# First graph's last state bounced as y, a whole last reset gate, and rests reordered in a gated graph kernel

## The chip, the cores and the metric

One Trainium2 chip; the kernel runs on all 8 of its cores, each on two of the 16 graphs, without talk between them. The metric is device time in microseconds (us) of the slowest core. Before: 132.15 us, the median of 3 runs (131.87 to 132.24).

## The reference

Each graph has 512 nodes with 256 features. Three steps of a gated update run on it, then a residual and a layer norm:

```python
for _ in range(3):
    a = adj @ h                                  # a_in and a_out are equal here
    av = concatenate([a, a])
    z  = sigmoid(av @ w3.T + b3 + h @ u3.T + bu3)
    r  = sigmoid(av @ w4.T + b4 + h @ u3.T + bu3)
    hv = tanh(av @ w5.T + b5 + (r * h) @ u5.T + bu5)
    h  = (1 - z) * h + z * hv
out = layernorm(x + h)                           # over the 256 features, eps 1e-5
```

## The kernel before

A core computes its two graphs alternately, step by step: six *units*, u = 0 to 5, where unit u does step u // 2 of graph u % 2. `G` is 2, `PLAIN` is 3, `LAST` is 5, `K` is 2 (halves of 128 features), `C` is 4 (chunks of 128 nodes), `CH` is 2, and a `half` is 256 of the 512 nodes. States are kept transposed, features on partitions and 512 nodes along the free axis, so a gate is a set of products of 128x128 weights with 512 columns. To keep precision, each operand is split into a head and a rest, and a product is three matmuls: head by head, rest by head, head by rest (the helper `weigh`, lines 513 to 515).

TensorE (PE) does for each unit, in this order: the aggregation with the adjacency (from unit 3 on by seven block products with the state's u3 products, `state_passes`, between them), the reset gate, the candidate's first part, the update gate, and the candidate's part with r * h (`reset_candidate`; from unit 2 on its second output is spread over the next unit's block products). PE executes its instructions in the order written, so each wait stands in front of all that follows.

ScalarE (ACT) makes the sigmoids and tanhs and the heads (rounded copies). VectorE (DVE) makes the rests (`rest`, line 933), r * h, the `kept` part (1 - z) * h, z * v, the new state, its 32x32 block transposes, and sums of blocks. For the next aggregation of a graph, the state must come with nodes on partitions: DVE transposes 32x32 blocks into `v`, SyncE (SP) sends them to a DRAM buffer (`bounce`), and SP and ACT each fetch half of them back into `hn` (`fetch_rows`, line 297). While one graph's state is on that way, PE works on the other graph. Order on each engine is written out by hand; semaphores tie the engines together.

The third unit (u = 2, equal to `G`) is the last one with a plain aggregation. DVE takes there: state, transposes, `adjacency_sums_rest(0)`, `plain_rests` (the `a_rest` that its reset gate needs), `adjacency_sums_rest(1)`, r * h and its rests, `state_rest` (`ht_rest` of the other graph, for the next unit's state products), then sums and rests of the fetched rows, then `keep`.

The last unit (u = 5, graph 1) runs in halves of nodes so that the end can overlap: reset gate, r, rh, head and rest exist once for each half, as do update gate and candidate. Its y = x + h is never formed as a new state: with `xh` = x + h, y = xh + (v - h) * z. The first half's y is made on DVE (`less_h`, `last_by_z`, an addition) and transposed by PE; the second half is transposed and added at once, by PE products with the identity (`turn`, line 658), of `xh` and of (v - h) * z. Graph 0 needs its last state only for its own y: the state comes back through the bounce as `moved` (a view of `hn`), DVE adds it to the rows of x in place (`first_graph_y`, line 1204), measures mean and variance (`bn_stats`, line 1281), POOL makes 1/deviation and offset, ACT normalises (line 904), SP stores. The last graph's four chunks are measured on DVE (lines 1295 and 1300) and normalised by ACT and DVE (lines 915 to 928, 1276).

## Time and profile before

| | us |
|---|---|
| median of 3 runs | 132.15 |
| the profiled execution's own time | 132.35 |
| its span, on core 5, the slowest of 8 (128.4 to 130.3) | 130.3 |
| PE busy | 122.1 (94%), 646 products |
| weight loads busy | 105.1 (81%) |
| DVE busy | 101.5 (78%), 210 instructions |
| ACT busy | 74.1 (57%), 146 instructions |
| POOL busy | 3.9 (3%) |

Times within a trace are us from the span's start. A line such as L513 is a line of the kernel before. A timeline row gives start, length, engine, line, operation, output<-inputs, tile shapes and how many instructions were merged; `[0.51 <-DVE a_rest L933]` means that the engine was idle for 0.51 us before it and that this DVE result ended the idle time. Instructions of one engine overlap in their ends: the next starts before the earlier one's recorded end, so the distance of starts ("pitch") is what an instruction costs in a stream. Names ending in `q` are instructions that issue a DMA, with their queue.

### The profile page before, as it was taken

Reading aid. Unit: us, or ns where it says so; the run is one execution under the profiler, and the core shown is the slowest. Engines: PE = TensorE matmul, PEld = TensorE weight load, DVE = VectorE, ACT = ScalarE, POOL = GpSimd, SP = SyncE. Lnnn points to the kernel's source line nnn. Section 1 sums busy time; section 2 is a strip of 40 time slices with the busy share of each in tenths; the row PEclk is TensorE's granted clock in tenths of the full one; section 3 lists DMA queues with packets and bytes.
Section 4 is the critical chain, followed back from the end, with each engine's and each line's share of the span. In section 5 each row is a group of like instructions: output and inputs, shape, how many; then the busy total and the mean of one; then the engine's idle time right before and its main releaser. Section 6 shows DMA issues by size and latency. Waiting matters only on the chain.

```text
span 130.3 us, 1851 instructions; the slowest of 8 cores (128.4 to 130.3 us)
## 1 busy us (share of the span) xinstructions
PE 122.1 (94%) x646; PEld 105.1 (81%) x646; DVE 101.5 (78%) x210; ACT 74.1 (57%) x146; POOL 3.9 (3%) x12
## 2 busy tenths in 40 slices
PE   6979999999999999899999999999999999999930
PEld 6947877888888888688889888899888898999920
DVE  0539789677969679959979839899579798669991
ACT  4224445949271399253896255986276844566642
POOL 2000000000000000000000000000000000001340
PEclk9999999999999999999999999999999999999997
DMA  4999992000056000550002350003430005600035
GB/s 142 168 313 291 319 292 90 0 0 0 3 161 148 13 8 0 161 161 0 0 0 60 106 161 0 0 0 110 140 72 5 0 3 161 161 5 0 0 131 191
DMA packets 11112, 11.65 MB, mean 89 GB/s; under 512 B 864, under 2 KB 9184, under 8 KB 11104
## 3 DMA queue, kind: packets, MB, share of 16 engines
q1 hardware_dynamic: 9664, 10.23, 26.8%
q10 hardware_dynamic: 1440, 1.31, 3.9%
q8 instruction: 5, 0.08, 0.3%
q14 instruction: 3, 0.02, 0.1%
HBM read 7.87 MB, written 3.67 MB: 89 GB/s over the span
## 4 chain that ended last, share of the span: by engine, by line
PE 73%; DMA 9%; ACT 6%; DVE 4%; issue 2%; POOL 1%; SPq 1%; POOLq 1%; ACTq 0%; DVEq 0%
PE ps_r L507 11%; PE ps_r L513 7%; PE ps_r L514 7%; PE ps_r L515 7%; DMA rows_raw<-in_rows 5%; PE ps_v L514 5%; PE ps_v L513 5%; PE ps_v L515 5%; DMA hn<-bounce 4%; PE ps_x L389 3%; PE ps_agg L446 3%; PE ps_agg L389 3%; PE ps_agg L448 3%; PE ps_agg L456 3%; PE ps_v L574 3%; PE ps_r L519 2%
## 5 line engine op out<-in xcount | busy, mean ns | idle before, releaser
L513 PE MATMUL ps_r<-a_head,w_head 128*128 128x512 f32 (+1 forms) x52 | 18.6, 358 | 0.5 <-DVE a_rest L933 0.5
L514 PE MATMUL ps_r<-a_rest,w_head 128*128 128x512 f32 (+1 forms) x52 | 18.6, 357 | 0.0
L515 PE MATMUL ps_r<-a_head,w_rest 128*128 128x512 f32 (+1 forms) x52 | 18.5, 357 | 0.0
L765 ACT ACTIVATE r<-ps_r,bias 128x512 f32<-128x512 f32 (+1 forms) x14 | 8.7, 627 | 14.1 <-PE ps_r L515 14.1
L1085 DVE TENSOR_TENSOR rh<-r,ht 128x512 f32<-128x512 f32 (+1 forms) x10 | 5.8, 584 | 8.2 <-ACT r L765 8.2
L513 PEld LDWEIGHTS ps_r<-a_head,w_head 128*128 128x128 f32 x52 | 9.8, 189 | 2.4 <-issue 0.9
L515 PEld LDWEIGHTS ps_r<-a_head,w_rest 128*128 128x128 f32 x52 | 9.8, 189 | 1.4
L514 PEld LDWEIGHTS ps_r<-a_rest,w_head 128*128 128x128 f32 x52 | 9.8, 189 | 1.4
L776 ACT ACTIVATE z<-ps_r,bias 128x512 f32<-128x512 f32 (+1 forms) x14 | 8.8, 626 | 2.5 <-PE ps_r L515 2.4
L933 DVE TENSOR_TENSOR rh_rest<-rh,rh_head 128x512 fp32r<-128x512 f32 (+1 forms) x14 | 8.3, 613 | 2.3 <-PE ps_x L389 1.8
L446 PE MATMUL ps_agg<-adj_head,hn_head 128*128 128x256 f32 x36 | 9.4, 284 | 0.0
L507 PE MATMUL ps_r<-ht_head,u_head 128*128 128x512 f32 x24 | 9.4, 392 | 0.0
L507 PE MATMUL ps_r<-ht_head,u_rest 128*128 128x512 f32 x24 | 9.4, 391 | 0.0
L448 PE MATMUL ps_agg<-adj_rest,hn_head 128*128 128x256 f32 x36 | 9.4, 282 | 0.0
L507 PE MATMUL ps_r<-ht_rest,u_head 128*128 128x512 f32 x24 | 9.4, 390 | 0.0
L513 PE MATMUL ps_v<-a_head,w_head 128*128 128x512 f32 (+1 forms) x24 | 8.9, 371 | 0.0
L514 PE MATMUL ps_v<-a_rest,w_head 128*128 128x512 f32 (+1 forms) x24 | 8.9, 371 | 0.0
L515 PE MATMUL ps_v<-a_head,w_rest 128*128 128x512 f32 (+1 forms) x24 | 8.9, 371 | 0.0
L771 ACT CAST rh_head<-rh 128x512 fp32r<-128x512 f32 (+1 forms) x14 | 7.7, 557 | 1.3 <-DVE rh L1085 1.3
L692 ACT ACTIVATE v<-ps_v,bias 128x512 f32<-128x512 f32 x10 | 6.9, 710 | 1.0 <-PE ps_v L574 1.0
L1102 DVE TENSOR_TENSOR v<-v,z 128x512 f32<-128x512 f32 x10 | 6.9, 687 | 0.7 <-ACT v L692 0.6
L446 PEld LDWEIGHTS ps_agg<-adj_head,hn_head 128*128 128x128 f32 x36 | 6.8, 189 | 0.6 <-ACT rh L704 0.3
(154 smaller groups left out, 310.6 us busy)
## 6 DMA issues: line engine op xcount, KB each, us to landing
bounce<-v SPq DMA_DIRECT2D x10, 256.0 KB, 2.6
rows_raw<-in_rows SPq DMA_DIRECT2D x3, 512.0 KB, 8.0
w_raw<-in_w_t SPq DMA_DIRECT2D x3, 512.0 KB, 12.0
hn<-bounce ACTq DMA_DIRECT2D x10, 128.0 KB, 3.4
hn<-bounce SPq DMA_DIRECT2D x10, 128.0 KB, 3.1
xt<-in_x_t SPq DMA_DIRECT2D x2, 512.0 KB, 12.4
u_raw<-in_u_t SPq DMA_DIRECT2D x2, 256.0 KB, 11.3
out<-rows_raw SPq DMA_DIRECT2D x1, 512.0 KB, 3.3
```

Of the source, the lines that this page charges most:

```text
L389: return nc.tensor.matmul(acc[:, k, :].rearrange("p (a n) -> p a n", n=HN), weights, plain(adjacency, c), start=first, stop=last)
L446: nc.tensor.matmul(acc, hn_head[:, h, c, :], adj_head[:, a, c, :], start=c == 0 and not joins, stop=False, skip_group_check=joins)
L448: nc.tensor.matmul(acc, hn_head[:, h, c, :], adj_rest[:, a, c, :], start=False, stop=False, skip_group_check=joins)
L507: nc.tensor.matmul(ps_r[:, o, :], weights[:, k, o * P:(o + 1) * P], state_part[:, graph(u), k, :], start=n % 6 == 0, stop=n % 6 == 5)
L513: nc.tensor.matmul(out_, whole, head[:, k, nodes], start=first, stop=False, skip_group_check=joins)
L514: nc.tensor.matmul(out_, whole, rest[:, k, nodes], start=False, stop=False, skip_group_check=joins)
L515: return nc.tensor.matmul(out_, low, head[:, k, nodes], start=False, stop=last, skip_group_check=joins)
L692: nc.scalar.activation(v[:, o, :], ps_v[:, o, :], ACT.Tanh, bias=bias[:, 2, o:o + 1]).then_inc(v_ready, 1)
L765: nc.scalar.activation(r[:, o, nodes], ps_r[:, o, nodes], ACT.Sigmoid, bias=bias[:, 1, o:o + 1]).then_inc(r_ready, 1)
L771: nc.scalar.copy(rh_head[:, k, nodes], rh[:, k, nodes]).then_inc(rh_head_ready, 1)
L776: nc.scalar.activation(z[:, o, nodes], ps_r[:, o, nodes], ACT.Sigmoid, bias=bias[:, 0, o:o + 1]).then_inc(z_ready, 1)
L933: return nc.vector.tensor_tensor(out_, whole, head.bitcast(F32), ALU.subtract)
```

## The change

Unit 4 adds x of graph 0 to `kept` (`keep_and_x`), so that the state which it makes, and which goes through the bounce, is y itself; `first_graph_y` falls away, the measurement and ACT's normalisation read `moved`, and the result goes to `first_out` (the rows of x). `xh` moves into the slot of graph 1's x and is formed in unit 4 (`new_state_plus_x`). The last unit's reset gate, r, rh, heads and rests are whole. For features of k = 1 in the second half, DVE makes xh - z * h ahead (`xh_less_h_by_z`, into `kept`), PE turns that in place of `xh`, and v * z without `less_h`. PE does the first half's transposes ahead of the last six `reset_candidate` products. ACT takes three of the first graph's normalisations ahead of the second half's first tanh, and both of the last graph's first-half chunks. The last graph's output lies in `hn_sums`. In the third unit `plain_rests` goes ahead of both `adjacency_sums_rest`, and `state_rest` behind the rests of the fetched rows. Cut to its core (the helpers' `nodes` and `half` arguments and the semaphores' names are left out):

```diff
@@ -200,7 +202,7 @@
-        xh = xt[:, 0, :, :]
+        xh = xt[:, 1, :, :]
@@ -284,10 +286,10 @@
-        first_graph = rows_raw[:, :, 0:D].rearrange("p c (m e) -> p c m e", e=E)
+        first_out = rows_raw[:, :, 0:D].rearrange("p c (m e) -> p c m e", e=E)
         moved = hn[:, :, :].rearrange("p q (k c e) -> p c (q k) e", c=C, e=E)
-        last_out = hn[:, :, :].rearrange("p q f -> p (q f)").rearrange("p (c d) -> p c d", d=D)
+        last_out = hn_sums[:, :, :, :].rearrange("p s c n -> p (s c n)").rearrange("p (c d) -> p c d", d=D)
@@ -628,21 +627,24 @@
+            def turn(c, k, part, **group):
+                return nc.tensor.matmul(ps_turned[c][:, k, :], part[:, k, c * P:(c + 1) * P], identity[:, :], **group)
             first, second = half_cols(0), half_cols(1)
             block_aggregation(LAST)
-            reset_gate(LAST, first)
+            reset_gate(LAST)
...
             candidate(LAST, ps_last[0], first)
-            reset_gate(LAST, second, half=1)
             candidate(LAST, ps_last[1], second, range(0, 1))
-            update_gate(LAST, first, reads=K)
+            update_gate(LAST, first)
             reset_candidate(LAST, ps_last[0], first)
...
             candidate(LAST, ps_last[1], second, range(1, K * K))
-            reset_candidate(LAST, ps_last[1], second, half=1)
+            reset_candidate(LAST, ps_last[1], second, outputs=range(1))
@@ -652,18 +654,20 @@
                                         identity[:, :]).then_inc(turned, 1)
-            def turn(c, k, part, **group):
-                return nc.tensor.matmul(ps_turned[c][:, k, :], part[:, k, c * P:(c + 1) * P], identity[:, :], **group)
-            pe.wait_ge(z_ready, 2 * LAST + 2 * K)
-            pe.wait_ge(v_ready, 2 * LAST + K)
+            reset_candidate(LAST, ps_last[1], second, outputs=range(1, K))
             pe.wait_ge(xh_ready, K)
             for k in range(K):
+                kept_part = kept if k == 1 else xh
+                pe.wait_ge(z_ready, 2 * LAST + K + k + 1)
+                if k == 1:
+                    pe.wait_ge(last_kept_ready, 1)
                 for c in range(CH, C):
-                    turn(c, k, xh, start=True, stop=False)
+                    turn(c, k, kept_part, start=True, stop=False)
             for k in range(K):
@@ -884,13 +888,11 @@
             gathers(LAST)
             fetch_second_rows(LAST)
-            for half in range(HALVES):
-                for o in range(K):
-                    reset_gate(LAST, o, half_cols(half), half)
-                for k in range(K):
-                    reset_head(LAST, k, half_cols(half), half)
+            for o in range(K):
+                reset_gate(LAST, o)
+            for k in range(K):
+                reset_head(LAST, k)
             for o in range(K):
@@ -900,20 +902,20 @@
                 for c in chunks:
-                    normalised = rows_raw[:, c, 0:D]
-                    nc.scalar.activation(normalised, normalised, ACT.Identity, bias=offset[:, 0, c:c + 1],
+                    nc.scalar.activation(first_out[:, c], moved[:, c], ACT.Identity, bias=offset[:, 0, c:c + 1],
                                          scale=rstd[:, 0, c:c + 1]).then_inc(out_ready, 1)
+            act.wait_ge(offset_ready, 1)
+            normalise_first(range(3))
             last_candidate(1, range(1))
-            act.wait_ge(offset_ready, 1)
-            normalise_first(range(1))
+            normalise_first(range(3, C))
             last_candidate(1, range(1, K))
-            normalise_first(range(1, C))
             act.wait_ge(offset_ready, 2)
-            nc.scalar.activation(last_rows(0), ps_turned[0], ACT.Identity, bias=offset[:, 1, 0:1],
-                                 scale=rstd[:, 1, 0:1]).then_inc(last_ready[0], 1)
+            for c in range(CH):
+                nc.scalar.activation(last_rows(c), ps_turned[c], ACT.Identity, bias=offset[:, 1, c:c + 1],
+                                     scale=rstd[:, 1, c:c + 1]).then_inc(last_ready[0], 1)
@@ -1079,21 +1081,28 @@
...
+            def keep_and_x(u, k):
+                dve.wait_ge(zbar_ready, 2 * u + k + 1)
+                nc.vector.tensor_tensor(kept[:, k, :], zbar[:, k, :], state(u)[:, k, :], ALU.mult).then_inc(kept_alone, 1)
+                dve.wait_ge(kept_alone, k + 1)
+                nc.vector.tensor_tensor(kept[:, k, :], kept[:, k, :], xt[:, 0, k, :], ALU.add).then_inc(kept_ready, 1)
@@ -1162,9 +1171,9 @@
                 if u >= G:
-                    adjacency_sums_rest(0)
                     plain_rests(u)
-                    adjacency_sums_rest(1)
+                    for part in range(2):
+                        adjacency_sums_rest(part)
@@ -1173,36 +1182,36 @@
                         state_rest(u, 1 - graph(u), k)
+                    if u == LAST - 1:
+                        for k in range(K):
+                            new_state_plus_x(k)
                 reset_state(u, 0)
...
                     reset_rest(u, k)
-                if u < PLAIN:
+                if u < G:
                     for k in range(K):
                         state_rest(u, 1 - graph(u), k)
-                if u < G:
                     adjacency_sums_of_quarters()
-                if u + 1 < PLAIN:
                     plain_rows_rests(u)
...
                     rows_ahead_rests(u)
-                for k in range(K):
-                    keep(u, k)
+                if u == G:
+                    for k in range(K):
+                        state_rest(u, 1 - graph(u), k)
+                for k in range(K):
+                    if u == LAST - 1:
+                        keep_and_x(u, k)
+                    else:
+                        keep(u, k)
...
                 nc.vector.tensor_tensor(xh[:, k, :], xt[:, 1, k, :], ht[:, 1, k, :], ALU.add).then_inc(xh_ready, 1)
-            def first_graph_y(half):
-                chunks = slice(half * CH, (half + 1) * CH)
-                dve.wait_ge(hn_sent, 16 * Q * LAST)
-                nc.vector.tensor_tensor(first_graph[:, chunks], first_graph[:, chunks], moved[:, chunks], ALU.add
-                                        ).then_inc(first_y_ready, 1)
@@ -1214,29 +1223,33 @@
-                dve.wait_ge(last_less_h, K * half + k + 1)
+                if (half, k) == (1, 1):
+                    dve.wait_ge(v_ready, 2 * LAST + 2 * K)
+                else:
+                    dve.wait_ge(last_less_h, K * half + k + 1)
                 dve.wait_ge(z_ready, 2 * LAST + K * half + k + 1)
                 nc.vector.tensor_tensor(v[:, k, cols], v[:, k, cols], z[:, k, cols], ALU.mult).then_inc(last_times_z, 1)
+            def xh_less_h_by_z():
+                k, cols = 1, half_cols(1)
+                dve.wait_ge(z_ready, 2 * LAST + 2 * K)
+                nc.vector.tensor_tensor(kept[:, k, cols], z[:, k, cols], state(LAST)[:, k, cols], ALU.mult
+                                        ).then_inc(last_h_times_z, 1)
+                dve.wait_ge(last_h_times_z, 1)
+                dve.wait_ge(xh_ready, K)
+                nc.vector.tensor_tensor(kept[:, k, cols], xh[:, k, cols], kept[:, k, cols], ALU.subtract
+                                        ).then_inc(last_kept_ready, 1)
...
                 for k in range(K):
-                    new_state_plus_x(k)
-                for k in range(K):
-                    reset_state(u, k, half_cols(0), 0)
-                for k in range(K):
-                    reset_rest(u, k, half_cols(0), 0)
-                for k in range(K):
-                    reset_state(u, k, half_cols(1), 1)
-                first_graph_y(0)
-                for k in range(K):
-                    reset_rest(u, k, half_cols(1), 1)
-                first_graph_y(1)
-                for half in range(HALVES):
-                    dve.wait_ge(first_y_ready, half + 1)
-                    measure_first(half)
+                    reset_state(u, k)
+                for k in range(K):
+                    reset_rest(u, k)
+                measure_first()
@@ -1258,29 +1271,30 @@
-                for k in range(K):
-                    less_h(1, k)
-                    last_by_z(1, k)
+                xh_less_h_by_z()
                 for c in range(CH):
                     measure(c)
+                less_h(1, 0)
+                last_by_z(1, 0)
                 moments(0)
+                last_by_z(1, 1)
                 for k in range(K):
...
-                for half in range(HALVES):
-                    c = half * CH + 1 - half
-                    dve.wait_ge(last_rstd_ready, half + 1)
-                    nc.vector.tensor_scalar(last_rows(c), ps_turned[c], mean_var[:, 1, c, 0:1], rstd[:, 1, c:c + 1],
-                                            ALU.subtract, ALU.mult).then_inc(last_ready[half], 1)
-            def measure_first(half):
-                for c in range(half * CH, (half + 1) * CH):
-                    last = nc.vector.bn_stats(stats[:, 0, c, :], rows_raw[:, c, 0:D])
-                if half == HALVES - 1:
-                    last.then_inc(stats_ready, 1)
+                c = CH
+                dve.wait_ge(last_rstd_ready, 2)
+                nc.vector.tensor_scalar(last_rows(c), ps_turned[c], mean_var[:, 1, c, 0:1], rstd[:, 1, c:c + 1],
+                                        ALU.subtract, ALU.mult).then_inc(last_ready[1], 1)
+            def measure_first():
+                dve.wait_ge(hn_sent, 16 * Q * LAST)
+                for c in range(C):
+                    last = nc.vector.bn_stats(stats[:, 0, c, :], moved[:, c])
+                last.then_inc(stats_ready, 1)
```

## Rows read from the trace of the kernel before

**Rows 1.** list of cores: span and mean granted clock of each core

```profile
core 0: 130.0 us, clock 0.991
...
core 5: 130.3 us, clock 0.995
```

**Rows 2.** timeline of PE, core 5 (start, us, what, [idle <-releaser]): third, fourth unit

```profile
54.33 0.47 PE L513 MATMUL ps_r<-a_head,w_head 128*128 128x512 f32 x1 [0.51 <-DVE a_rest L933]
...
66.77 0.40 PE L507 MATMUL ps_r<-ht_head,u_head 128*128 128x512 f32 x1
```

**Rows 3.** windows view, core 0: length, busy us (instructions) of each engine, clock, DMA

```profile
52.00:54.40 2.40, 2.40 (x13) 1.97 (x12) 2.40 (x4) 1.27 (x3) 0.00 (x0) 1.00 0.77 205
```

**Rows 4.** timeline of DVE, core 5, in the third unit

```profile
52.39 1.18 DVE L933 TENSOR_TENSOR adj_rest<-adj_sums,adj_head 128x1024 fp32r<-128x1024 f32 x1
53.50 1.28 DVE L933 TENSOR_TENSOR a_rest<-ps_agg,a_head 128x512 fp32r<-128x512 f32 x2
...
60.07 1.29 DVE L933 TENSOR_TENSOR ht_rest<-ht,ht_head 128x512 fp32r<-128x512 f32 x2
```

**Rows 5.** waits of PE's weight loads, core 0: us in total, times, longest

```profile
PEld ps_agg L446 <- ACT rh L704: 0.3, 1, 0.3
```

**Rows 6.** timeline of ACT, core 0, from third to fourth unit

```profile
62.20 1.14 ACT L749 CAST hn_head<-hn_sums 128x512 fp32r<-128x512 f32 x2 [1.81 <-DVE hn_sums L982]
```

**Rows 7.** timeline of PE, core 5, at the end

```profile
122.29 0.60 PE L653 MATMUL ps_x<-identity,v 128*128 128x128 f32 x4
...
124.06 0.49 PE L658 MATMUL ps_r<-identity,v 128*128 128x128 f32 x2
```

**Rows 8.** timeline of ACT, core 5, in the last unit

```profile
110.62 0.84 ACTq L297 DMA_DIRECT2D hn<-bounce  x2
...
121.76 0.47 ACT L864 ACTIVATE v<-ps_agg,bias 128x256 f32<-128x256 f32 x1 [1.32 <-PE ps_agg L515]
...
122.99 1.57 ACT L904 ACTIVATE rows_raw<-rows_raw,offset,rstd 128x256 f32<-128x256 f32 x3
...
127.28 0.51 ACT L928 ACTIVATE hn<-hn,rstd 128x256 f32<-128x256 f32 x1
```

**Rows 9.** windows view, core 5: first half's reset gate, fifth unit's, row landing

```profile
110.77:112.20 1.43, 1.43 (x13) 1.43 (x12) 0.85 (x3) 0.47 (x1) 0.00 (x0) 1.00 0.31 64
92.10:94.82 2.72, 2.72 (x13) 2.25 (x12) 1.28 (x3) 0.69 (x1) 0.00 (x0) 1.00 0.52 136
114.00:114.50 0.50, 0.50 (x7) 0.50 (x6) 0.24 (x1) 0.00 (x0) 0.00 (x0) 1.00 0.00 0
```

**Rows 10.** timeline of DVE, core 5, from fifth to last unit

```profile
94.39 0.69 DVE L1085 TENSOR_TENSOR rh<-r,ht 128x512 f32<-128x512 f32 x1 [1.44 <-ACT r L765]
...
96.36 1.47 DVE L933 TENSOR_TENSOR rh_rest<-rh,rh_head 128x512 fp32r<-128x512 f32 x2
...
102.49 0.69 DVE L1096 TENSOR_TENSOR kept<-zbar,ht 128x512 f32<-128x512 f32 x1 [0.47 <-ACT zbar L781]
103.37 0.69 DVE L1102 TENSOR_TENSOR v<-v,z 128x512 f32<-128x512 f32 x1 [0.19 <-ACT v L692]
...
109.31 0.42 DVE L933 TENSOR_TENSOR a_rest<-ps_agg,a_head 128x256 fp32r<-128x256 f32 x1 [0.38 <-ACT a_head L714]
```

**Rows 11.** timeline of DVE, core 5, at the end

```profile
118.01 1.40 DVE L1281 BATCH_NORM_STATS2 stats<-rows_raw 128x6 f32<-128x256 f32 x4
...
120.01 0.75 DVE L1211 TENSOR_TENSOR v<-v,ht 128x256 f32<-128x256 f32 x2
...
122.27 0.42 DVE L1211 TENSOR_TENSOR v<-v,ht 128x256 f32<-128x256 f32 x1 [0.17 <-ACT v L864]
122.73 0.42 DVE L1219 TENSOR_TENSOR v<-v,z 128x256 f32<-128x256 f32 x1
...
125.68 0.28 DVE L1300 BATCH_NORM_STATS2 last_stats<-ps_v 128x6 f32<-128x128 f32 x1
```

**Rows 12.** timeline of POOL, core 5, at the end

```profile
121.45 0.37 POOL L363 TENSOR_TENSOR offset<-less_mean,rstd 128x4 f32<-128x4 f32 x1
```

45 lines of the change are left out of this document (22 added, 23 removed).

## Prediction

> **What bounds the kernel now.** I read the list of cores first. The time belongs to the slowest of eight cores, and in this execution that is core 5, closely followed by core 0 [rows 1]. The profiled execution took 132.35 us for a span of 130.3, so 2.05 us lie outside the span; the median of the runs shown is 132.15, 0.2 below it. The page then says that TensorE (PE) is busy for 94% of the span, so a saving must remove PE work, remove a PE wait, or shorten the stretch after PE's last product. Three places that the change touches come out of the waits of PE and of the end of the chain.
>
> First, core 5's PE stands 0.51 us before the third unit's reset gate, waiting for VectorE's (DVE's) `a_rest` [rows 2]. Core 0 has no such gap: PE is busy for all of 2.40 us there [rows 3]. So this is the stall of the slowest core, not of all. The reader is to see its cause on DVE: `adj_rest`, 1.18 us long, runs ahead of the `a_rest` pair [rows 4].
>
> Second, a wait of 0.3 us before the fourth unit's third block product, on ScalarE's (ACT's) copy `rh` [rows 5]. The waits of all eight cores have this row. ACT is late there because it first stood 1.81 us for DVE's `hn_sums` [rows 6], and everything behind on its queue, that copy among it, came later; DVE was then on the `ht_rest` pair, on core 5 1.29 us long [rows 4].
>
> Third, the end. PE reaches the transposes of the first half at 122.29 [rows 7] and the last normalising step ends at 127.28 + 0.51 = 127.79 [rows 8]. In between DVE is nearly without a pause, so there the length of DVE's list counts. All moments of the last unit are given below as T + x, with T = 110.77, where its reset gate starts on PE [rows 9].
>
> **The change part by part.**
>
> *Third unit's rests.* `a_rest` moves ahead of `adj_rest`, so it is ready about 1.1 us earlier, more than the 0.51 (up to some 0.8 with PE's slow first products behind the stall). Core 5's stall goes. Behind it, the `ht_rest` pair moves behind the `hn_sums` and `hn_rest` steps: two passes, pitch 0.61 each (a pair lasts 1.28, one 0.67), so `hn_sums` start 1.2 us earlier and ACT with them. The 0.3 us goes on every core: the row needs only 0.3 of the 1.2. What is late next is PE itself, since the `tanh` ahead of that copy waits for PE's products. The moved `ht_rest` ended at 61.4; behind four sums (two pitches of 0.33, two of 0.46) and three rests (0.6 each) it ends near 64.8, an estimate from these pitches. PE asks for it with the fourth unit's first state product at 66.77 [rows 2], or 66.0 without the stall: over 1 us of cover. If that cover were gone, PE would stall one for one.
>
> *Fifth unit, additions on DVE.* `new_state_plus_x` (two passes, 1.29 with the last one whole, by [rows 4]) goes in front of `rh`, where DVE stood 1.44 us waiting for ACT [rows 10]: hidden, cover 0.15 us. `keep_and_x` adds two passes behind the two `kept`. The idle time there is 0.47 + 0.19 [rows 10]. Chain: `kept` starts 101.33 (102.49 less 0.47 and 0.69), its dependent add 0.73 later, second `kept` 0.61, its add 0.73, `times_z` 0.61: 104.01 instead of 103.37, so DVE enters the last unit 0.64 us late. What hides it: DVE stood 0.38 us at 109.31 for ACT [rows 10], and the `a_rest` behind that end near 110.4, after the change at 110.7; PE wants the second pair only three products into the reset gate, at T + 0.68 = 111.45. Nothing on PE.
>
> The transposed blocks are late by the same 0.64, so the bounce is too, on SP's queue and on ACT's. On ACT the row fetch (110.62, 0.84 us [rows 8]) stands ahead of the first reset gate: it would end at 112.10. The first sigmoid is due at T + 1.56 = 112.33 (pattern of the fifth unit, whose `rh` starts 2.29 us after its gate: 94.39 less 92.10 [rows 9, 10]). Cover 0.23 us. The rows have landed by 114.00 now, when the DMA engines go quiet [rows 9], so by T + 3.9 after the change.
>
> *Whole reset gate.* 24 products of 256 columns take 2 x 1.43 = 2.87 us, 12 of 512 take 2.72 [rows 9]: 0.15 us less PE work. In the narrow form the weight loads fill the whole window (PEld 1.43 of 1.43), in the wide one 2.25 of 2.72. The Trainium skill ("TensorE: Matmul & The Clock Gate", Back-to-back issue gap) gives an isolated gap of N/2.4 + 2.5 ns; an estimate from it is 2.62 against 2.59 us, a gain of 0.03 only. I keep the rows' 0.15.
>
> But whole width makes the chain r, `rh`, head, rest longer before anything can use it. In the fifth unit's pattern it ends at 96.36 + 1.47 = 97.83, which is T + 5.73 [rows 10]. PE asks for the first rest after the gate and 27 products of 0.12 (12 of the candidate's first half, 3 of its second, 12 of the update gate): 2.72 + 3.24 = T + 5.96, and for the second three products later, T + 6.32. Cover 0.59.
>
> *The end.* DVE no longer forms y of the first graph there (two passes of 512, 1.3 us) but still measures it. Four `bn_stats` start at T + 5.73 in place of 118.01 = T + 7.24. From that start to the offset's end on POOL it was 121.45 + 0.37 - 118.01 = 3.81 us [rows 11, 12], so offsets are ready at T + 9.54; and 2.0 us to `less_h` (118.01 to 120.01), so T + 7.73. A sigmoid or tanh of 256 columns is ready 0.66 us after its products: the 90th product of the old order ends its turn at T + 10.80 = 121.57, the tanh starts at 121.76 and takes 0.47 [rows 8]. Three pairs of passes at pitch 0.33, with one short wait for the second tanh (products end T + 7.40, ready T + 8.06), end the first half's y at T + 9.9. PE gets to the transposes after the gate and 66 products (39 up to the first half's end, 27 of the second), 2.72 + 66 x 0.12 = T + 10.64, so it does not wait, with 0.7 to spare. Four transposes take 0.44 (0.60 for four with the last one's tail, [rows 7]); the last six products end at T + 11.80.
>
> ACT, after the second half's z (products end T + 8.84, ready T + 9.50), takes three normalisations at pitch 0.49 (three in 1.57 [rows 8]) from T + 9.58, so the tanh starts at T + 11.05 instead of 121.76 = T + 10.99: no gain from the earlier products, and DVE needs it (ready T + 11.52) only at T + 11.86, after `xh_less_h_by_z` and two `measure` steps. Cover 0.34. Then a dependent `less_h`, `last_by_z` (0.46 + 0.42), the moments (0.47), and `last_by_z` of the last quarter without a `less_h` before it, from T + 13.13 to T + 13.55. Two turns on PE behind it (0.06 + 0.49 + 0.22 [rows 7]) let the last `measure_features` start at T + 14.35; before, it started at 125.68 = T + 14.91, because `measure` and moments stood behind the last product with z. Less 0.05 for the step that now waits on the very last turn: 0.5 us, of which 0.15 is the whole gate's.
>
> A dependent DVE step has pitch 0.46 (122.27 to 122.73), independent ones 0.33 (0.75 for two) [rows 11]. The Trainium skill ("VectorE: DVE Perf Modes", The DRAIN you can't avoid) measured chains with and without a semaphore as equal; by it the pitch would be 0.33 throughout and the end some 0.13 shorter. The rows disagree, and the sum stays with them.
>
> Not in the trace: `bn_stats` and ACT's normalisation on `moved`, with runs of 32 elements. Nearest is the old y addition that read the same view; it is hidden among passes of the usual length. Bounds: -0.1 to +0.4 us for the four; I take 0. Turns of `kept` in place of `xh`: the same instruction, 0.
>
> **Sum.** Every core: 0.3 + 0.5 = 0.8. Core 5 also 0.5 to 0.8, which leaves it at 130.3 - 1.45 = 128.85. Core 0 then sets the end: 130.0 - 0.8 = 129.2, with 2.05 around it 131.25. Against the profiled 132.35 that is 1.1 less. The median of before is 0.2 below that execution and I do not know that its slowest core had the stall, so between 0.8 and 1.1 off 132.15: **131.2 us**.
>
> **The rivals.** (a) *The end gives nothing*: offsets come 0.85 us later than I work out (`bn_stats` slower on the strided view, POOL later), the three normalisations push the tanh, and DVE waits there. For it: cover is only 0.34. Against: landing is early. Only 0.3 per core and core 5's stall go: 129.7 + 2.05 = 131.75, down to no difference on the median.
>
> (b) *The whole gate turns against us, slower than before*: the bounce comes late, and on ACT's queue the row fetch stands in front of the first whole sigmoid. Price: every microsecond beyond the covers (0.23 on ACT, then 0.34 at the tanh) goes through r, rest, measurement and offset to the end. It decides from a fetch 0.57 us later than I expect; to cancel the 1.1 gain takes 1.67, to be slower by 0.4 some 2.1: **132.55**. Against it: with 0.64 added, the landing still leaves 1.9 us before the measurement. The Trainium skill ("Perfetto Trace Analysis", Optimizing Scalar/DVE Operations) says that breaking up instructions may let work finish sooner where these engines cause bubbles; this undoes such a split. The rows speak against harm: 0.59 cover.
>
> (c) *The stall was the time*: the slowest core of the median run had it and the others are well behind, so all of 0.8 + 0.75 counts: **130.6**. (d) *The reorder does not do what it says*: ACT's `a_head` is what PE waits for in the third unit, or `ht_rest` behind the other rests is asked for too early; then 0.5 us for the end alone: 131.65.
>
> **How the numbers follow.** Forecast 0.50, (c) 0.12, (a) 0.18, (b) 0.09, (d) 0.11. The range reaches from (c) with its bound, 130.5, to (a) without the stall, 131.95; (b) is left out. A measurement here can tell about 0.3%, or 0.4 us, from no change. Faster by more than that (below 131.75): the forecast, (c), half of (a), two thirds of (d), 0.78 together, less some for costs that I did not see: 0.74. Within: 0.17. Slower: 0.09.
>
> **What would show it.** Core 5's PE row with 0.5 behind `a_rest` is gone, and on all cores the weight load's 0.3 behind `rh`; `times_z` of the last unit some 0.6 late against PE with no PE gap behind it; the reset gate in 2.72; first sigmoid at T + 1.56; offset ready near T + 9.5; PE at the transposes without a wait; last feature step near T + 14.35. Wrong if DVE stands before `less_h` of the second half, if PE waits for `last_y_ready`, or if the cores keep their order and distance.

## The result and the profile after

The changed kernel takes **130.94 us** (median of 6 runs, 130.41 to 131.54) against 132.09 (6 runs, 131.87 to 132.30): ratio 0.9898, 95% interval 0.9867 to 0.993, so 0.9 to 1.8 us less. The forecast was 131.2. The profiled execution took 130.41 us for a span of 128.6.

The list of cores, after (span, mean granted clock), beside [rows 1]. Core 5, the slowest of the profiled execution before, now ends 0.2 us ahead of the slowest two:

```profile
core 0: 128.6 us, clock 0.991
...
core 5: 128.4 us, clock 0.997
core 6: 126.6 us, clock 0.992
core 7: 128.6 us, clock 0.997
```

The page's busy times after (us, share of the span, instructions) say little: PE, DVE and ACT are within 0.5 us of before.

```profile
PE 122.4 (95%) x634; PEld 104.9 (82%) x634; DVE 101.0 (79%) x206; ACT 74.1 (58%) x143; POOL 3.9 (3%) x12
```

To say where the time went, I cut every core's span at the starts of the six reset gates on PE (T is the last of them), which the timeline of PE gives. What follows ACT's last step is the stores:

| us | before | after |
|---|---|---|
| second to third gate | 19.04, core 5 19.71 | 19.04 on all |
| third to fourth | 18.98 to 19.01, core 5 19.10 | 18.69 to 18.70, core 0 18.78 |
| fourth to fifth, fifth to last | 18.66 to 18.68 each | the same |
| T to the first half's transposes on PE | 11.51 or 11.52 | 10.63 or 10.64 |
| T to the end of ACT's last step | 17.01 or 17.02 | 16.39 or 16.40 |
| from there to the end of the span | 2.49 to 2.86 | 2.48 to 2.80 |

So each core gained 0.63 at the end, and seven of the eight gained 0.30 in the third unit; core 0, whose fetched rows landed late there, gained 0.21. Core 5 also gained its stall of 0.67. Core 0 shows what a single pair of profiles can hide: its span fell by 1.4, of which 0.51 lies ahead of its second gate (35.07 against 34.56), where nothing was changed. The first gate starts at 17.2 to 19.5 us on the cores of these runs, whatever the kernel, and core 6's short 126.6 is such an early start (17.19). The cut leaves that out.

The span is not all of the time. What a run takes beyond the span of its slowest core was 2.04 to 2.16 us in 47 runs of the kernel before and of the two kernels below that share its end, and 1.74 to 1.86 in 35 runs of the changed kernel and of those that share its whole last gate. In the six runs of the result the slowest span has a median of 129.15 and the rest one of 1.80; the 33 runs of the kernel before in the longer series below have 130.0 or 130.1, and 2.08. So of the 1.15 us, about 0.9 lie inside the span, and nearly 0.3 outside it, where the cut and the traces show nothing.

PE, core 5, at the third gate: no idle time before it, where [rows 2] had 0.51.

```profile
53.52 0.39 PE L515 MATMUL ps_r<-a_head,w_head 128*128 128x512 f32 x1
```

DVE, core 5, in the third unit: `a_rest` ahead of the adjacency's rests, `ht_rest` last, the reverse of [rows 4].

```profile
51.72 1.25 DVE L935 TENSOR_TENSOR a_rest<-ps_agg,a_head 128x512 fp32r<-128x512 f32 x2
52.89 2.34 DVE L935 TENSOR_TENSOR adj_rest<-adj_sums,adj_head 128x1024 fp32r<-128x1024 f32 x2
...
59.18 0.42 DVE L976 TENSOR_TENSOR hn_sums<-hn 128x256 f32<-128x256 f32 x1
...
62.59 1.29 DVE L935 TENSOR_TENSOR ht_rest<-ht,ht_head 128x512 fp32r<-128x512 f32 x2
```

The last unit on core 0, T = 109.72. First ACT, beside [rows 8]:

```profile
109.96 0.84 ACTq L299 DMA_DIRECT2D hn<-bounce  x2
111.28 0.69 ACT L769 ACTIVATE r<-ps_r,bias 128x512 f32<-128x512 f32 x1 [2.44 <-PE ps_r L517]
...
119.12 1.58 ACT L905 ACTIVATE rows_raw<-hn,offset,rstd 128x256 f32<-128x256 f32 x3
120.60 0.46 ACT L868 ACTIVATE v<-ps_agg,bias 128x256 f32<-128x256 f32 x1
...
124.11 1.02 ACT L917 ACTIVATE hn_sums<-ps_x,offset,rstd 128x256 f32<-128x256 f32 x2 [1.94 <-POOL offset L365]
125.02 0.47 ACT L925 ACTIVATE hn_sums<-ps_v,less_mean 128x256 f32<-128x256 f32 x1
125.60 0.51 ACT L930 ACTIVATE hn_sums<-hn_sums,rstd 128x256 f32<-128x256 f32 x1
```

DVE, beside [rows 11]. The four `bn_stats` on the strided `moved` take the same 1.40 us as on the rows before; then, at 120.88, DVE stands 0.49 us for PE's transposes; from there to the last feature step (the last `last_stats` row, where a quarter of 128 features is measured) there is no gap over 0.18.

```profile
113.96 1.46 DVE L935 TENSOR_TENSOR rh_rest<-rh,rh_head 128x512 fp32r<-128x512 f32 x2
115.34 1.40 DVE L1296 BATCH_NORM_STATS2 stats<-hn 128x6 f32<-128x256 f32 x4
...
118.83 0.77 DVE L1272 TENSOR_TENSOR v<-v,xt 128x256 f32<-128x256 f32 x2
...
120.88 0.76 DVE L1309 BATCH_NORM_STATS2 stats<-ps_x 128x6 f32<-128x256 f32 x2 [0.49 <-PE ps_x L655]
121.56 0.41 DVE L1220 TENSOR_TENSOR v<-v,ht 128x256 f32<-128x256 f32 x1
122.00 0.42 DVE L1231 TENSOR_TENSOR v<-v,z 128x256 f32<-128x256 f32 x1
122.34 0.24 DVE L1322 BATCH_NORM_AGGREGATE mean_var<-stats 128x2 f32<-128x6 f32 x2
...
122.76 0.42 DVE L1231 TENSOR_TENSOR v<-v,z 128x256 f32<-128x256 f32 x1
...
123.98 0.30 DVE L1314 BATCH_NORM_STATS2 last_stats<-ps_v 128x6 f32<-128x128 f32 x1
...
125.54 0.54 DVE L1289 TENSOR_SCALAR hn_sums<-ps_r,mean_var,rstd 128x256 f32<-128x256 f32 x1 [0.74 <-POOL rstd L362]
```

PE's transposes and POOL's offset and last 1/deviation (`rstd`), beside [rows 7] and [rows 12]:

```profile
120.35 0.60 PE L655 MATMUL ps_x<-identity,v 128*128 128x128 f32 x4
```

```profile
118.78 0.20 POOL L365 TENSOR_TENSOR offset<-less_mean,rstd 128x4 f32<-128x4 f32 x1
...
124.81 0.69 POOL L362 TENSOR_TENSOR rstd<-var_eps,minus_half 128x2 f32<-128x2 f32 x1 [0.73 <-DVE var_eps L1301]
```

### The profile page after: what moved, and what is told of

Read it like the earlier page. It is cut to its first block, busy times and chain, and to the rows that moved or that the text cites. A ratio compares the mean times of both kernels' runs of the same rounds, so it can differ in the third digit from the quotient of the medians.

```text
span 128.6 us, 1820 instructions; the slowest of 8 cores (126.6 to 128.6 us)
## 1 busy us (share of the span) xinstructions
PE 122.4 (95%) x634; PEld 104.9 (82%) x634; DVE 101.0 (79%) x206; ACT 74.1 (58%) x143; POOL 3.9 (3%) x12
## 4 chain that ended last, share of the span: by engine, by line
PE 87%; DMA 5%; DVE 2%; issue 1%; POOL 1%; SPq 1%; POOLq 1%; ACT 0%; ACTq 0%
PE ps_r L509 13%; PE ps_r L517 8%; PE ps_r L515 8%; PE ps_r L516 8%; PE ps_agg L391 8%; PE ps_v L517 7%; PE ps_v L515 7%; PE ps_v L516 7%; DMA rows_raw<-in_rows 5%; PE ps_x L391 4%; PE ps_agg L448 3%; PE ps_agg L450 3%; PE ps_agg L458 3%; PE ps_v L573 3%; PE ps_r L521 2%
## 5 line engine op out<-in xcount | busy, mean ns | idle before, releaser
L516 PE MATMUL ps_r<-a_rest,w_head 128*128 128x512 f32 (+1 forms) x48 | 17.8, 372 | 0.0
L515 PE MATMUL ps_r<-a_head,w_head 128*128 128x512 f32 (+1 forms) x48 | 17.8, 372 | 0.0
L769 ACT ACTIVATE r<-ps_r,bias 128x512 f32<-128x512 f32 x12 | 8.1, 687 | 13.4 <-PE ps_r L517 13.4
L1087 DVE TENSOR_TENSOR rh<-r,ht 128x512 f32<-128x512 f32 x8 | 5.4, 691 | 8.3 <-ACT r L769 8.3
L516 PEld LDWEIGHTS ps_r<-a_rest,w_head 128*128 128x128 f32 x48 | 9.1, 189 | 1.6
L517 PEld LDWEIGHTS ps_r<-a_head,w_rest 128*128 128x128 f32 x48 | 9.0, 188 | 1.6
L935 DVE TENSOR_TENSOR rh_rest<-rh,rh_head 128x512 fp32r<-128x512 f32 x12 | 8.1, 689 | 2.2 <-PE ps_x L391 1.8
L775 ACT CAST rh_head<-rh 128x512 fp32r<-128x512 f32 x12 | 7.3, 619 | 1.2 <-DVE rh L1087 1.2
L450 PEld LDWEIGHTS ps_agg<-adj_rest,hn_head 128*128 128x128 f32 x36 | 6.8, 189 | 0.6
L458 PE MATMUL ps_agg<-adj_head,hn_rest 128*128 128x256 f32 x36 | 7.2, 280 | 0.0
## 6 DMA issues: line engine op xcount, KB each, us to landing
u_raw<-in_u_t SPq DMA_DIRECT2D x2, 256.0 KB, 11.2
```

The source lines that it names most:

```text
L450: nc.tensor.matmul(acc, hn_head[:, h, c, :], adj_rest[:, a, c, :], start=False, stop=False, skip_group_check=joins)
L458: last = nc.tensor.matmul(acc, hn_rest[:, h, c, :], adj_head[:, a, c, :], start=False, stop=c == CH - 1, skip_group_check=joins)
L515: nc.tensor.matmul(out_, whole, head[:, k, nodes], start=first, stop=False, skip_group_check=joins)
L516: nc.tensor.matmul(out_, whole, rest[:, k, nodes], start=False, stop=False, skip_group_check=joins)
L517: return nc.tensor.matmul(out_, low, head[:, k, nodes], start=False, stop=last, skip_group_check=joins)
L769: nc.scalar.activation(r[:, o, :], ps_r[:, o, :], ACT.Sigmoid, bias=bias[:, 1, o:o + 1]).then_inc(r_ready, 1)
```

## The experiments

Below, "gate to gate", "transposes" and "last step" are the distances of the table above: from T to PE's first transpose, and from T to the end of ACT's last step. They repeat to 0.03 us over cores, but for the few places named. A "cover" is how much later a step can come before anything waits for it. Times of a whole run scatter by some tenths, in part through the start; where the time of a single run is given, I draw nothing from it.

**The third unit alone.** `rests_only` is the kernel before with the new order of the rests and nothing else; `no_rests` is the changed kernel with the old order; `a_rest_only` is the kernel before with `plain_rests` moved ahead and `ht_rest` left.

```diff
-                    adjacency_sums_rest(0)
                     plain_rests(u)
-                    adjacency_sums_rest(1)
+                    for part in range(2):
+                        adjacency_sums_rest(part)
```

> The kernel before with the third unit's rests reordered and nothing else. My theory: on every core the third unit's reset gate to the fourth's takes 18.69 us on PE (18.99 before), no core waits before the third unit's reset gate, and the last reset gate to the last ScalarE step stays 17.02. Time 0.3 us below before, to 0.9 where the slowest core had the stall: 131.2 to 131.8. Rival, the reorder does nothing because another wait takes its place: 18.99 stays, and the time is that of before.

> The changed kernel with the third unit's rests put back in the old order. My theory: third gate to fourth 18.99 us on every core, on a core whose rows land late also a wait of some 0.5 before the third gate; the last reset gate to the last ScalarE step 16.39 as in the changed kernel. Time 0.6 to 0.7 us below before, some 131.4. Rival, the end gives nothing to the median and all of the gain is the third unit's stall: the time of before, 132.1.

> The kernel before with a_rest ahead of both adjacency rests in the third unit, and state_rest left where it was. My theory: second gate to third 19.04 us on every core, no wait for a_rest before the third gate, but third gate to fourth still 18.99, as ScalarE still waits some 1.8 us for hn_sums. Rival, the copy was late because of the a_rest order: 18.69 to 18.8.

`rests_only`: 131.61 against 132.17 us, ratio 0.9961 (0.9935 to 0.9987); third to fourth gate 18.69 or 18.70 on all cores, last step 17.01 or 17.02 as before. `no_rests`: 131.13, ratio 0.9921 (0.9893 to 0.9949); last step 16.39 or 16.40, third to fourth gate 18.99 to 19.10, and on four of eight cores the stall is back (second to third gate 19.08 to 19.46). Two rows of `no_rests`, PE and the weight loads of core 2 (the idle time in such a PE row is 0.16 less than the gate's delay, here 0.42 and in [rows 2] 0.67, as the recorded end of the product before it lies that much behind the usual pitch):

```profile
53.76 0.47 PE L515 MATMUL ps_r<-a_head,w_head 128*128 128x512 f32 x1 [0.26 <-DVE a_rest L935]
```

```profile
PEld ps_agg L448 <- ACT rh L708: 0.4, 1, 0.4
```

`a_rest_only` (one run, 131.89): 19.04 on all cores, but third to fourth still 18.98 to 19.01. So the 0.3 comes from the other move, `ht_rest` behind the fetched rows' rests. That `plain_rests` takes the stall, this run alone doesn't show, nor does `rests_only`: in the old order a core stalls only where its fetched rows land late. DVE then stands before `hn_rest`, ahead of all that leads to `a_rest`; on core 5 of the kernel before and core 2 of `no_rests`:

```profile
45.13 1.30 DVE L933 TENSOR_TENSOR hn_rest<-hn,hn_head 128x512 fp32r<-128x512 f32 x2 [1.07 <-ACT hn_head L759]
```

```profile
44.57 1.29 DVE L935 TENSOR_TENSOR hn_rest<-hn,hn_head 128x512 fp32r<-128x512 f32 x2 [0.82 <-ACT hn_head L763]
```

The stalls are 0.67 and 0.42, and on the other three cores 0.04, 0.21 and 0.26 for waits of 0.44, 0.60 and 0.66: on all five the stall is the wait less 0.40, and the other eleven cores with the old order wait 0.24 or less. In the two runs named the longest wait is 0.41, so they would hardly have stalled in either order. But of the 96 core profiles with the new order of `a_rest` (12 kernels), 16 have waits of 0.45 to 1.20, and none has a stall: this shows the move's worth. The two halves of the change are also independent: the places that one moves don't move with the other.

**One part of the end undone at a time.** `split_gate` has the last reset gate, sigmoids, `rh`, heads and rests in halves again; `late_transposes` puts the four transposes behind the last six products; `y_on_dve` adds y on DVE into the rows of x, measures and normalises from there, with the plain `keep` in the fifth unit; `less_h_back` turns `xh` and forms `less_h` for the last quarter again.

```diff
 split_gate
-            for o in range(K):
-                reset_gate(LAST, o)
+            for half in range(HALVES):
+                for o in range(K):
+                    reset_gate(LAST, o, half_cols(half), half)
 late_transposes
-            reset_candidate(LAST, ps_last[1], second, outputs=range(1))
+            reset_candidate(LAST, ps_last[1], second)
 y_on_dve
+                    nc.vector.tensor_tensor(first_out[:, chunks], first_out[:, chunks], moved[:, chunks], ALU.add)
 less_h_back
-                xh_less_h_by_z()
                 ...
                 moments(0)
+                less_h(1, 1)
                 last_by_z(1, 1)
```

> The changed kernel with the last unit's reset gate (products, sigmoids, rh, rests) in two halves again. Marks on every core, from the start of that gate: changed kernel 10.63 us to the first half's transposes on PE, 16.39 to the last normalising step on ACT. My theory (the whole gate gives back 0.15 of PE work, and costs nothing because its longer chain has cover): transposes at 10.78, last step 16.5 to 16.6; eight more DVE and ACT instructions of half width also make the first graph's measurement start later. Rival (the whole gate costs as much by its longer chain as it saves): transposes at 10.63 or earlier, last step at 16.39 or earlier. Time by the theory 0.15 us above the changed kernel.

> The changed kernel with the first half's four transposes put behind the last six products of the second half's candidate, as before; all else changed. Theory (the end is DVE's list, which stands for the transposes before it measures): transposes at 11.35 from the gate in place of 10.63, last normalising step at 17.1 in place of 16.39, so this place alone is worth as much as the whole end. Rival (the place is worth nothing, since PE does the same work either way and the last turns end at the same moment): last step at 16.4.

> The changed kernel, but the first graph's y is added on DVE from the bounced state and the rows, two passes of 512 ahead of its measurement, as before; the fifth unit's additions of x go, the row normalisation reads the sums. Theory: DVE's list is 1.3 us longer ahead of the first half's y, of which the covers (0.7 at the transposes, 0.5 at the measurement) hide a part: PE waits some 0.5 us at the transposes, which start at 11.2 from the gate, the offset is ready at 10.5, the last normalising step comes 0.8 to 0.9 later, at 17.2 to 17.3. Rival (the additions were hidden and the bounce as y is worth nothing): 16.4 to 16.5. In the fifth unit DVE enters the last unit 0.64 us earlier than in the changed kernel, and no PE product moves by that.

> The changed kernel with the last quarter's old form: xh is turned for it, and v less h is formed on DVE after the first half's moments, so one dependent DVE step more ahead of its turn. Theory: last normalising step 0.4 us later (16.8 from the gate), transposes unmoved at 10.63. Rival (the last quarter is not what ends last): 16.4.

| | transposes | last step | above the changed kernel | one run, us |
|---|---|---|---|---|
| changed kernel | 10.63 | 16.39 | | 130.41 |
| split_gate | 10.80 | 16.66 | 0.27 | 131.16 |
| late_transposes | 11.35 | 17.11 | 0.72 | 131.28 |
| y_on_dve | 10.73 | 17.23 | 0.84 | 131.23 |
| less_h_back | 10.63 | 16.85 | 0.46 | 130.81 |

Each part is needed, and together the four losses (2.29) are 3.6 times the gain of 0.63. `late_transposes` and `y_on_dve` even end later than the kernel before (17.02). So an undo doesn't give a part's share of the gain; it shows which chain comes forward when the part is missing. Two of the four went another way than I had written. `y_on_dve` has no 0.5 us at the transposes (10.73, not 11.2), and yet ends where I said: DVE stands for the tanh instead. `split_gate` loses 0.27, more than PE's 0.17 and more than I had written (0.1 to 0.2). The rows name the same place in both, DVE's step behind the second half's first tanh. In `split_gate` its cause lies far ahead: ACT and DVE stand for the second half of the gate (core 0, T = 109.85), which PE does behind twelve products of the candidate:

```profile
113.65 0.47 ACT L773 ACTIVATE r<-ps_r,bias 128x256 f32<-128x256 f32 x1 [0.79 <-PE ps_r L517]
```

```profile
114.16 0.42 DVE L1092 TENSOR_TENSOR rh<-r,ht 128x256 f32<-128x256 f32 x1 [0.84 <-ACT r L773]
```

`y_on_dve`, core 0 (T = 109.73), DVE:

```profile
115.36 1.29 DVE L1295 TENSOR_TENSOR rows_raw<-rows_raw,hn 128x512 f32<-128x512 f32 x2
...
122.39 0.42 DVE L1218 TENSOR_TENSOR v<-v,ht 128x256 f32<-128x256 f32 x1 [0.27 <-ACT v L869]
```

`late_transposes`, core 0, DVE: the wait for the transposes, 0.49 in the changed kernel, is 1.21, and the whole 0.72 goes through to the end.

```profile
121.52 0.76 DVE L1308 BATCH_NORM_STATS2 stats<-ps_x 128x6 f32<-128x256 f32 x2 [1.21 <-PE ps_x L655]
```

**The covers measured.** `measure_later1` and `measure_later3` put one and three (`range(3)`) additions of 512 columns, whose result nothing reads, in front of the first graph's measurement. `four_norms` puts all four of that graph's normalisations ahead of the tanh.

```diff
+                for n in range(1):
+                    nc.vector.tensor_tensor(spare[:, n, :], xt[:, 0, 0, :], xt[:, 0, 1, :], ALU.add)
                 measure_first()
```

```diff
-            normalise_first(range(3))
+            normalise_first(range(C))
             last_candidate(1, range(1))
-            normalise_first(range(3, C))
```

> The changed kernel with one unused addition of 512 columns on DVE (about 0.61 us) ahead of the first graph's measurement; nothing else differs. It measures the covers that the forecast rests on. Theory from the changed kernel's rows (first half's y ends 0.75 us ahead of PE's transposes, DVE stands 0.49 us before the measurement, the tanh is ready 0.4 us before DVE asks for it): transposes unmoved at 10.63 from the gate, last normalising step 0.1 to 0.2 us later, 16.5 to 16.6. Rival (DVE's list is what ends last throughout, no cover): 17.0.

> The changed kernel with three such unused additions (1.83 us) ahead of the first graph's measurement. Theory: covers of 0.5 to 0.6 us used up, the rest one for one: transposes at 11.7, PE stands about 1.0 us there, last normalising step 1.2 to 1.4 us later, 17.6 to 17.8. Rival (the measurement is far from the chain that ends last): under 0.5 later.

> The changed kernel with all four normalisations of the first graph's rows on ACT ahead of the second half's first tanh, in place of three. It measures the cover at that tanh (0.34 us in the forecast). Theory: tanh at 11.4 from the gate in place of 10.88, its output ready at 11.85, when DVE is just done with the measurement; last step 0 to 0.15 later, at 16.4 to 16.55. Rival (the tanh is what DVE stands for): 0.5 later, 16.9.

`measure_later1` (one run, 131.22): transposes 10.63, last step 16.62 to 16.65. `measure_later3` (132.46; its slowest core also lost 0.84 in the third unit, of which below): transposes 11.33, last step 17.83. `four_norms` (130.76): 10.63 and 16.43 or 16.44, but 16.66 to 16.68 on cores 3 and 6. All three moved the tanh of the second half; the table puts that shift beside the shift of DVE's step behind it (core 0; core 2 and core 3 of `four_norms`), both against the changed kernel's T + 10.88 and T + 11.84 on its core 0:

| | tanh later by | DVE's step later by | difference |
|---|---|---|---|
| four_norms, core 2 | 0.49 | 0.02 | 0.47 |
| four_norms, core 3 | 0.74 | 0.27 | 0.47 |
| measure_later1 | 0.68 | 0.21 | 0.47 |
| split_gate | 0.73 | 0.25 | 0.48 |
| y_on_dve | 1.29 | 0.82 | 0.47 |
| measure_later3 | 1.89 | 1.42 | 0.47 |

Five kernels give one cover: **0.47 us** between the tanh and DVE's need of it. Past it every hundredth goes to DVE one for one, and to the last step within 0.03. The changed kernel itself has one of two values: on its cores 3, 4 and 6 the tanh starts at T + 11.12 or 11.13, so 0.23 of the cover is left there, and DVE's step is at T + 11.84 all the same. The rows for one of the six, `measure_later3` on core 0 (T = 109.19), PE, ACT and DVE; PE stands 0.55 at the transposes, DVE 0.26 for the tanh:

```profile
120.52 0.68 PE L656 MATMUL ps_x<-identity,v 128*128 128x128 f32 x4 [0.55 <-DVE v L1275]
```

```profile
120.47 1.59 ACT L906 ACTIVATE rows_raw<-hn,offset,rstd 128x256 f32<-128x256 f32 x3 [1.77 <-POOL offset L366]
121.96 0.45 ACT L869 ACTIVATE v<-ps_agg,bias 128x256 f32<-128x256 f32 x1
```

```profile
122.45 0.43 DVE L1221 TENSOR_TENSOR v<-v,ht 128x256 f32<-128x256 f32 x1 [0.26 <-ACT v L869]
```

The cover at the transposes comes out of the same kernels. In `measure_later3` the first addition of y starts at T + 10.77 and PE at T + 11.33, 0.56 later; in `y_on_dve` it is T + 10.17 and T + 10.73, again 0.56. In the changed kernel that addition starts at 118.83, T + 9.11, so PE could start at T + 9.67 and comes at T + 10.63: cover 0.96.

**The tail.** In the changed kernel two chains reach ACT's last step together: its own shift (the row less its mean) ends at 125.02 + 0.47 = 125.49, POOL's second 1/deviation at 124.81 + 0.69 = 125.50. `moments_behind` puts the last quarter's product ahead of the first half's moments, so that the second 1/deviation comes earlier. `tail_shared` adds that DVE, idle there, writes one of the two rows that ACT writes behind the first offset.

```diff
 moments_behind, tail_shared
-                moments(0)
                 last_by_z(1, 1)
+                moments(0)
 tail_shared (ACT, then DVE)
-            for c in range(CH):
+            for c in range(1, CH):
...
-                c = CH
-                dve.wait_ge(last_rstd_ready, 2)
+                for half in range(HALVES):
+                    c = CH * half
+                    dve.wait_ge(last_rstd_ready, half + 1)
```

> The changed kernel with the last product with z ahead of the first half's moments on VectorE. My theory is that at the end VectorE's list before that product, and then PE's two turns behind it, set the time: the product starts at T + 12.62 instead of 13.04, the moments lie beside the turns, and the last ScalarE step ends near T + 16.1 instead of 16.39, so 0.25 to 0.3 us less than the changed kernel. Rival, POOL or the stores set the end: T + 16.39 stays, or the first half's store moves the end later by 0.1.

> Meant to beat both kernels. The kernel with the last quarter's product ahead of the moments brought the second rstd 0.3 us forward, but its last step came 0.09 late: ACT writes two rows of the first half behind the first offset, then shifts and scales its own last row, and that queue ended last. Here DVE, which stands idle until the second rstd, writes the first of those rows. Theory (two chains were level there, ACT's queue and POOL's second rstd): ACT's scale starts as the second rstd is there, at 15.5 from the gate, last step ends near 16.05, 0.3 to 0.4 earlier than in the changed kernel; time 0.3 us below it. Rival (the first offset or DVE's own row is late and holds the last step): 16.4 or later.

`moments_behind`: 130.74 us, ratio 0.9885 (0.9843 to 0.9927), not to be told from the changed kernel by time; last step 16.48 or 16.49, 0.09 later. My theory missed. Its rows (core 0, T = 109.86) tell why: POOL's 1/deviation is there at 125.34, T + 15.48 instead of T + 15.78, but the first offset comes later, ACT's two rows with it, and ACT's shift ends only at 125.80.

```profile
124.65 0.69 POOL L362 TENSOR_TENSOR rstd<-var_eps,minus_half 128x2 f32<-128x2 f32 x1 [0.27 <-DVE var_eps L1301]
```

```profile
124.41 1.02 ACT L917 ACTIVATE hn_sums<-ps_x,offset,rstd 128x256 f32<-128x256 f32 x2 [2.10 <-POOL offset L365]
125.33 0.47 ACT L925 ACTIVATE hn_sums<-ps_v,less_mean 128x256 f32<-128x256 f32 x1
125.83 0.51 ACT L930 ACTIVATE hn_sums<-hn_sums,rstd 128x256 f32<-128x256 f32 x1
```

`tail_shared`: 130.44 us (6 runs), ratio 0.9883 (0.9858 to 0.9907); last step 16.09 on all cores. ACT and DVE, core 0 (T = 109.63): with one row less, ACT's shift ends at 125.11, level again with POOL's 1/deviation, and ACT's last step starts 0.30 earlier.

```profile
124.19 0.56 ACT L917 ACTIVATE hn_sums<-ps_x,offset,rstd 128x256 f32<-128x256 f32 x1 [2.10 <-POOL offset L365]
124.65 0.46 ACT L925 ACTIVATE hn_sums<-ps_v,less_mean 128x256 f32<-128x256 f32 x1
125.21 0.51 ACT L930 ACTIVATE hn_sums<-hn_sums,rstd 128x256 f32<-128x256 f32 x1
```

```profile
124.32 0.54 DVE L1289 TENSOR_SCALAR hn_sums<-ps_x,mean_var,rstd 128x256 f32<-128x256 f32 x1
125.16 0.54 DVE L1289 TENSOR_SCALAR hn_sums<-ps_r,mean_var,rstd 128x256 f32<-128x256 f32 x1 [0.29 <-POOL rstd L362]
```

So there is a version whose end is 0.30 us shorter than the changed kernel's on every core. The time of the whole kernel says as much as its interval does: it beats the kernel before, while against the changed kernel the two intervals overlap.

## Why the prediction held, and where its steps were off

**Third unit.** Right in the main. The 0.3 behind ACT's copy `rh` went on seven cores of the profile (0.30 by the cut); the stall, put at 0.5 to 0.8, was 0.67. One step was wrong: what is late next was said to be PE itself, but on core 0 it is the landing of the fetched rows, and 0.09 of the 0.3 stayed. That the slowest core would be another one then came out too, but the 128.6 of core 0 was not reached by the forecast's terms alone: its own gains, 0.21 and 0.63, lead to 129.1, and 0.51 came from an earlier start.

**The time outside the span.** The sum carried 2.05 us over from the kernel before without a reason. The runs show 1.80, and this is most of what the forecast was off: its slowest span of 129.2 stands against a median of 129.15, its 131.2 against 130.94. That the span came out so close is in part luck, as the gain at the end was too small and that of core 0 in the third unit too large. Where the 0.28 came from is open. `no_rests` (median 1.78) has it and `rests_only` (2.11) has not, so it goes with the changed end; the single run of `split_gate`, 1.96, lies between (the other three undoings, on the same chip, have 1.78 to 1.83), which points to the whole gate for a part.

**The end, 0.5.** Right in mechanism, too small: 0.63. The mis-sized term is DVE's list behind the transposes. It starts as forecast (T + 11.84; the prediction had 11.86), but the dependent step, the product and the moments up to the last `last_by_z` take 1.20 instead of 1.27, so that step starts at T + 13.04, not 13.13. (The parts that the prediction names there, 0.46, 0.42 and 0.47, make 1.35; its 1.27 would come out with a spacing of 0.34 in place of the length 0.42. Measured: 0.44, 0.34 and 0.42.) From it to the last feature step it is 1.22 in both. And from the last feature step to the end of ACT's last step it is 2.13 (16.39 less 14.26) against 2.11 before (17.02 less 14.91), so what lies behind the last feature step, the wait for the very last turn in it, costs 0.02, not 0.05. Start 0.02, list 0.07, wait 0.03: that is the missing 0.12.

The dependent step still has pitch 0.44 (121.56 to 122.00), and the next, which needs nothing of it, follows after 0.34 (122.00 to 122.34). By the rule that the prediction took from the Trainium skill ("VectorE: DVE Perf Modes", The DRAIN you can't avoid) the end would have been some 0.13 shorter; about that much came, but not for this reason, and the measured pitches decide.

**The whole gate.** Of the 0.5 the prediction gave it 0.15, for PE alone. `split_gate` shows PE's part as 0.17 (10.80 less 10.63). The Trainium skill ("TensorE: Matmul & The Clock Gate", Back-to-back issue gap) put it at 0.03 by the estimate; the measurement decides for 0.17. But the halves cost 0.27 at the end, by another way: PE does the second half of the gate behind twelve products of the candidate, DVE stands 0.84 and 0.29 us for its r, `bn_stats` start at T + 6.26 instead of 5.62, and the tanh, 0.73 late, is past its cover. The prediction's early T + 5.73 had this gain in it; I called the longer chain only a risk and didn't count that the second half's r comes earlier. Broken up, the measurement started 0.64 later. So the rule that breaking up instructions may let work finish sooner (the Trainium skill, "Perfetto Trace Analysis", Optimizing Scalar/DVE Operations) isn't borne out here.

**Offset and covers.** On core 0 and four others the offset is ready at T + 9.26 instead of 9.54: `bn_stats` start 0.11 earlier, and the offset step on POOL takes 0.20 instead of the 0.37 of [rows 12]. Hence the tanh at T + 10.88, not 11.05, and its cover 0.47, not 0.34. On the other three cores POOL's step takes 0.51, and the cover is 0.23. The cover at the transposes is 0.96, not 0.7, because PE's first transposes need only the first of the two additions; the second ends at T + 9.88, where the prediction had 9.9.

**The fetch.** DVE entering the last unit 0.64 late was too much. Between `y_on_dve` and the changed kernel, both on core 0, ACT's row fetch starts at T - 0.15 and T + 0.24, so 0.39 later: in `y_on_dve` DVE's second product with z starts 0.81 behind the step ahead of it, in the changed kernel 0.60, so 0.2 us of waiting there takes the rest. `a_rest` starts at 108.27 and 108.26 with T equal within 0.01, so nothing on PE, as forecast. The first sigmoid came at T + 1.56 as predicted, with 0.48 of cover instead of 0.23.

**The rivals.** (a) and (b) fell because the covers held, but `measure_later3` shows their mechanism: 1.83 us more ahead of the measurement, and the end is at 17.83, 0.81 later than in the kernel before. The end's gain is gone with a tanh 1.10 late (0.47 + 0.63); the prediction had put that point at 0.85. (d) fell by `rests_only` and `a_rest_only`. (c), that the slowest core of the usual run has the stall, is right in part: `no_rests` has it on four of eight cores, by 0.04 to 0.42, so it is commoner than the one core of [rows 2]. But the time doesn't need it: inside the span the medians fell by about 0.9, which is what most cores gained without any stall.

**What stays open.** How often the slowest core of a run has the stall, the times can't tell (the interval is 0.8 wide). What makes up the time outside the span, and why the changed end shortens it, no trace shows. Nor did I try what spreads the first gate's start over 2 us.

## What to carry to other kernels

Cut a span at marks that each core passes, and compare the distances: most repeat to 0.02 us where whole times scatter by 0.5, and a change's terms can be read one by one. Then compare the sum with the whole time: here nearly 0.3 us lay outside the span, and a forecast that carried that part over missed it. Measure a cover by pushing the step under it, at two sizes: where both give the same difference, it is one chain, and the point from which it decides is known. A step that is late on some cores by itself, as the landing of the rows was, gives the same measurement. And after a chain has been shortened, look at what else arrives with it; here the last step had two suppliers level within 0.01 us, and an order that pulled one forward pushed the other back, so the end came later.

## What the runs showed of the hardware

The same offset step on POOL (128x4) takes 0.20, 0.37 or 0.50 to 0.51 us, and by the traces it depends on where it falls among DVE's passes. In the seven kernels where it starts 0.10 us behind DVE's first addition of y, it takes 0.37 on all 56 cores. In the seven others, the changed kernel among them, it starts 0.03 to 0.05 ahead of that addition: it takes 0.20 on 42 cores, where DVE's second addition follows the first by 0.35 or 0.36, and 0.50 or 0.51 on 14 (three in the changed kernel), where DVE's second follows by 0.33 or 0.34, as where POOL takes 0.37. So one of the two engines comes later by its meeting with the other. In `four_norms` the long one cost the end 0.23 us or more on two cores; core 3:

```profile
118.68 0.51 POOL L365 TENSOR_TENSOR offset<-less_mean,rstd 128x4 f32<-128x4 f32 x1
```

```profile
118.71 0.76 DVE L1271 TENSOR_TENSOR v<-v,xt 128x256 f32<-128x256 f32 x2
...
121.71 0.43 DVE L1219 TENSOR_TENSOR v<-v,ht 128x256 f32<-128x256 f32 x1 [0.19 <-ACT v L868]
```

There it spans DVE's whole first addition of y (start 118.71). The Trainium skill ("SBUF — State Buffer", Who interferes with whom) says that a DVE instruction with two inputs in SBUF contends with a GpSimd instruction that reads SBUF, and that the order of issue decides who blocks. The rows agree in the main: by the recorded starts POOL is ahead by 0.03 in the long case, by 0.03 to 0.05 in the short one, so the nearer tie goes to DVE. Which of the two reads first, they don't show. No run here moved the one against the other on purpose, so this is read from rows, not shown.

And what decides in the third unit is now a transfer. On core 5 of the changed kernel the fetched rows are there when DVE asks for them at `hn_sums` (59.18, no idle time before). Now and then they land late, and PE's wait of [rows 5] comes back: in `less_h_back`, whose edit is far behind, core 5 took 19.37 from third to fourth gate. Of the 88 core profiles with both moves (11 kernels), 7 stand out, by 0.09 to 0.84 over 18.69. DVE's waits for the rows there are 0.91 to 1.65, each some 0.82 above what PE loses, and waits of up to 0.76 on other cores cost nothing: the cover is 0.82. DVE and PE on core 5 of `less_h_back`:

```profile
60.00 0.42 DVE L974 TENSOR_TENSOR hn_sums<-hn 128x256 f32<-128x256 f32 x1 [1.50 <-DMA hn<-bounce]
```

```profile
65.92 0.38 PE L448 MATMUL ps_agg<-adj_head,hn_head 128*128 128x256 f32 x1 [0.41 <-ACT rh L706]
```
